# Issuing the two chunks of a batch alternately on the upper and lower 64 rows of TensorE, in the merge of a scan and an attention branch

**Trace summary.** How to read it: one execution, slowest core, us unless ns; L and a number is a source line. 1 busy time by engine, 2 the same in 40 slices (tenths; PEclk the granted TensorE clock), 3 DMA queues, 4 the chain that set the end, 5 groups by cost and what they waited for, 6 DMA issues and landing times. The chain is left out here.

```text
span 1491.8 us, 19927 instructions
## 1 busy us (share of the span) xinstructions
PE 1207.3 (81%) x6200; PEld 402.4 (27%) x6201; DVE 1094.6 (73%) x1993; ACT 1052.7 (71%) x1355; POOL 430.5 (29%) x243
## 2 busy tenths in 40 slices
PE   3688499999999298988788988889888886943992
PEld 1333122222222011111111111111111115933991
DVE  6888499999999277787577876778877772761442
ACT  3667399999999299898788987889888880011230
POOL 0012200000000234554344544344464430107044
PEclk9888555555555589999999999999999996856996
DMA  5369831111110699999999999999999949102233
GB/s 158 113 214 294 270 75 43 40 35 33 43 44 22 164 248 229 245 237 228 228 226 234 234 239 255 225 244 228 242 240 234 239 109 264 39 0 80 69 91 98
DMA packets 109020, 244.53 MB, mean 164 GB/s; under 512 B 19744, under 2 KB 52064, under 8 KB 105568
## 3 DMA queue, kind: packets, MB, share of 16 engines
q1 hardware_dynamic: 101456, 236.62, 61.7%
q0 software_dynamic: 2048, 4.20, 1.0%
q10 hardware_dynamic: 5424, 2.56, 0.7%
HBM read 199.82 MB, written 43.52 MB: 163 GB/s over the span
## 5 line engine op out<-in xcount | busy, mean ns | idle before, releaser
L858 ACT ACTIVATE main_prob<-main_score 128x1024 f32<-128x1024 f32 x512 | 490.1, 1030 | 39.1 <-PE main_score L873 39.0
L836 POOL TENSOR_TENSOR main_state<-main_u,main_b_rows 128x1024 f32<-128x1024 f32 x128 | 315.1, 2462 | 385.1 <-DMA main_u<-u 383.4
L921 DVE TENSOR_TENSOR_SCAN main_state<-main_decay,main_state 128x1024 f32<-128x1024 f32 x128 | 292.4, 2284 | 158.2 <-POOL main_state L836 113.1
L873 PE MATMUL main_score<-q_stack,k_stack 96*128 96x512 bf16 x1024 | 300.1, 397 | 116.1 <-ACT main_prob L858 105.5
L661 ACT ACTIVATE max_over<-max_gap 128x512 f32<-128x512 f32 x512 | 305.3, 597 | 27.7 <-PE max_second L649 20.4
L669 DVE CUSTOM_DVE_ANT_0 max_over<-max_second,max_over 128x512 f32<-128x512 f32 x512 | 313.0, 703 | 3.9 <-ACT max_over L661 3.9
L648 PE MATMUL max_gap<-max_k_max,max_q_max 32*128 32x512 bf16 x512 | 296.4, 580 | 22.0 <-DMA max_k_max<-k_gap_parts 20.5
L649 PE MATMUL max_second<-max_k_max,max_q_max 32*128 32x512 bf16 x512 | 308.1, 603 | 0.0
L886 PE MATMUL main_head_out<-main_prob,main_v_cols 128*32 128x512 f32 x2048 | 283.4, 626 | 0.6 <-ACT main_prob L858 0.6
L928 DVE TENSOR_TENSOR main_state<-main_state,main_c_rows 128x1024 f32<-128x1024 f32 x128 | 202.2, 1579 | 3.3
L850 ACT ACTIVATE main_decay<-main_dt,a_rates 128x1024 f32<-128x1024 f32 x128 | 143.9, 1124 | 75.4 <-DVE main_state L921 48.9
(11 more groups left out here) (153 smaller groups left out, 980.1 us busy)
## 6 DMA issues: line engine op xcount, KB each, us to landing
main_dt<-dt SPq DMA_DIRECT2D x128, 512.0 KB, 11.0
main_u<-u SPq DMA_DIRECT2D x128, 512.0 KB, 10.7
k_stack<-k_parts SPq DMA_DIRECT2D x48, 192.0 KB
q_stack<-q_parts SPq DMA_DIRECT2D x16, 576.0 KB
max_q_max<-q_parts SPq DMA_DIRECT2D x32, 256.0 KB
zgate<-proj_zg SPq DMA_DIRECT2D x8, 512.0 KB, 4.8
xconv<-proj_xc SPq DMA_DIRECT2D x8, 512.0 KB, 5.2
dt<-proj_dt SPq DMA_DIRECT2D x8, 512.0 KB, 4.4
```

Of the source, the lines that this page charges most:

```text
L836: pool.tensor_tensor(state[n % RING][:], u[n % SPREAD][:], b_rows[i // HALVES % 2][:], ALU.mult).then_inc(ub_done, 1)
L858: act.activation(prob[step % PROBS][:, x % 2 * 2:x % 2 * 2 + 2, :], score[x % 2][:], ACT.Exp, scale=SCALE).then_inc(exp_done, 1)
L873: mm = pe.matmul(score[x % 2][:, k, :], k_stack[g][:, h * SEQ + m * P:h * SEQ + (m + 1) * P], q_stack[g][:, h * SEQ + c * HALF:h * SEQ + ( ...
L921: dve.tensor_tensor_scan(h[:], decay[:], h[:], 0.0, ALU.mult, ALU.add).then_inc(scan_done, 1)
```

**Starting point.**

| what | value |
|---|---|
| median of three runs | 1502.79 us |
| the profiled execution, and its span | 1493.53 us, 1491.8 us |
| busy share of the span: PE, PEld, DVE, ACT, POOL | 81%, 27%, 73%, 71%, 29% |
| granted TensorE clock, mean of the span | 0.807 |
| first scan product of the merge starts, last one starts | 1247.0 us, 1305.0 us |
| addition that ends the merge (`logits`) starts | 1326.57 us |
| L1020 MATMUL in the merge | 256 records, 37.2 us busy, mean 311 ns |
| L1020 LDWEIGHTS in the merge | 256 records, 35.5 us busy, mean 222 ns |
| granted clock, 1246 to 1258 / 1258 to 1288 / 1288 to 1325 us | 0.55 / 1.00 / 0.67 to 0.69 |

**Computes.**

```python
x = L0_attn_x
xn = _layernorm(x, axis=-1)
# first branch
y = ys.swapaxes(0, 1)
y = y + x_conv * D_param
y = y * jax.nn.silu(z_branch)
return y @ W_out
# second branch
x = x + _msa(_layernorm(x, ln1_w, ln1_b), w_qkv, w_proj)
x = x + _moe_mlp(_layernorm(x, ln2_w, ln2_b), gate_w, gate_b, w1, w2)
# both
x = x + _L0_attn_ref(xn, ...) + _L0_ffn_ref(xn, ...)
```

**Change tried.** The product of a batch's two chunks is issued at the start of the batch, matmul by matmul in turn: first rows 0 to 63 into `scan[0]`, then rows 64 to 127 into `scan[1]`. The number and the shape of the matmuls stay. The pair waits for the addition of the batch before (`scan_added` of 2b) where each chunk waited for that of two chunks before.

```diff
-            def scan_product(c):
-                if c >= 2:
-                    pe.wait_ge(scan_added, c - 1)
+            def scan_products(b):
+                if b:
+                    pe.wait_ge(scan_added, b * CPB)
                 for t in range(TPC):
-                    b, tile = (c * TPC + t) // TPB, (c * TPC + t) % TPB
-                    own = slice(tile // TPC * SUB_CH, (tile // TPC + 1) * SUB_CH)
                     for q in range(SUBS):
-                        mm = pe.matmul(scan[c % 2][:, t * P:(t + 1) * P], y_gated[own, SUBS * b + q, t * P:(t + 1) * P],
-                                       w_out[own, q, :], start=q == 0, stop=q == SUBS - 1)
-                mm.then_inc(scan_done, 1)
+                        for c in range(CPB):
+                            own = slice(c * SUB_CH, (c + 1) * SUB_CH)
+                            mm = pe.matmul(scan[c][:, t * P:(t + 1) * P], y_gated[own, SUBS * b + q, t * P:(t + 1) * P],
+                                           w_out[own, q, :], start=q == 0, stop=q == SUBS - 1)
+                            if (t, q) == (TPC - 1, SUBS - 1):
+                                mm.then_inc(scan_done, 1)
...
             for c in range(CHUNKS + 2 * CPB):
                 if c < CHUNKS:
-                    scan_product(c)
+                    if c % CPB == 0:
+                        scan_products(c // CPB)
```

**Outcome.** The edit saved 0.74% of the run time.

The changed kernel takes 1490.82 us (median of ten runs) beside 1502.49 us for the kernel before in runs of its own; the ratio is 0.9926, with a 95% interval of 0.9904 to 0.9947. That is 11.7 us less, or between 8.0 and 14.4 us by the interval.

What follows compares the result with a forecast made beforehand. TensorE and VectorE take turns as the merge's limit. Pairing saves 15 to 18 us of TensorE time; waits and VectorE's pace leave about 11, half clock takes back 5 to 8, net 4 to 5: 1498 us, between 1491 and 1506.

Steps and rivals of the forecast that it cites:

- The pairs run together: Merge, scan products: both chunks take about one's time, 3.83 us less per batch at full clock, 15 to 18 us in four.
- The pair's wait for the addition of the batch before: Merge, batch boundaries: TensorE stands still 1.6 us at two or three of three, costing 3 to 5 us.
- the 1.6 us forecast: Merge: TensorE's idle time per boundary, from the end of the attention product, 1268.98, to the end of the addition, 1270.59.
- VectorE's norms and additions set the pace then: Merge, middle batches: VectorE becomes the limit, leaving about 11 us of gain if the clock stays full.
- Half clock gives back 5 to 8 us: Merge: idler TensorE likelier gets half clock; one or two scan pairs and small products slow, leaving 4 to 5 us net.
- The case against a gain: Merge: weight loads don't overlap across halves, nothing gained; waits and more half clock make 1507 us; chance of slower 0.13.

Runs made afterwards that it cites:

- the kernel without alternation: Changed kernel, but all 16 matmuls of one chunk issued before the other chunk's; 1513.53 us (ratio 1.0097), repeated 1516.05 us (1.0110), against the kernel before.

**Why the prediction had the direction and the pairing right, and the size too small.**

The change brought 11.7 us (1502.49 to 1490.82 us). The main cause of the gain is that matmuls on the upper and the lower 64 rows of the array, with their weight loads, run at the same time when they stand next to each other in TensorE's queue. In the changed kernel the 64 records of a batch's two products take 3.84 us at full clock, 60 ns each. With the same order of the stage but one chunk's matmuls after the other's, 64 take 7.07 us (110 ns each); with the banks in turn but both chunks on the upper rows, 7.41 us. So it is neither the order of the stage nor the alternation of the banks.

The forecast went by these steps.

- The pairs run together, and four batches save TensorE 15 to 18 us. That held: the scan products' busy time in the merge fell from 37.2 to 21.2 us, by 16.0. The Trainium skill, page "TensorEngine Tiling (Array Packing)", section "Tiling Modes", says that tiles of 64 rows by 128 columns make two independent ones, which can load weights and multiply in parallel, and its section "Overview" puts the gain at up to 2x. The trace agrees: 7.07 / 3.84 = 1.84, below that bound.

- The pair's wait for the addition of the batch before costs 3 to 5 us at two or three boundaries. TensorE stood still 3.0 and 1.7 us at two of them, 4.7 together. The third was hidden behind transposes and gate products. With free banks for the second and the third batch the waits were gone, and the merge, from VectorE's first addition to its last (`logits`), fell from 59.7 us (57.6 in a second trace) to 56.8; so 0.9 to 2.9 us of the waits reached the end of the merge in the traces, while the whole time does not tell the two kernels apart. The first wait was longer than the 1.6 us forecast, as VectorE also waited 1.6 us for the load of x. The 1.6 us had been read from the first chunk of a batch, 1268.98 to 1270.59 us, not from the second; that changes little, as the second chunk of the batch ahead gives 1.5 us (1263.23 to 1264.75).

- VectorE's norms and additions set the pace then, and about 11 us of gain are left at full clock. The size came out in one execution: nearly the whole middle of the merge of the changed kernel ran at full clock there (mean 0.96), and its stretch from the first scan record to the `logits` was 68.2 us against 79.6 before, 11.4 us less. That TensorE was no longer the limit all through fits: it was busy 46.2 of 48 us in the middle of the merge before, and 34.9 of 44 after.

- Half clock gives back 5 to 8 us of that, as one or two pairs and the small products beside them run slower, so that the net gain is 4 to 5 us. This is the step that failed. It counted on more half clock than before, because TensorE would stand still more. The traces don't show more: the kernel before spent about 10.6 us of the middle of its merge at half clock, with one product at 7.04 us; the changed one spent about 10.6 us there in one trace and 3.4 in the other. Nor is the mean clock of the whole span lower: 0.803 to 0.810 in ten executions of the changed kernel, 0.798 to 0.811 in 38 of the kernel before. The cost that the step put on half clock looks too high as well. In the changed kernel's first trace one later pair took 6.71 us instead of 3.84, with some small products beside it, and the stretch was 69.9 us, only 1.7 us more than in the execution at nearly full clock. These are two single executions, and their first waits differ too, so the 1.7 us are not a clean price of the clock.

- The case against a gain was that weight loads do not overlap across the halves, so that the kernel would get slower. It was drawn from 16 records of the gate product at 122 ns each with only 8 moving columns. It did not come about: loads on the two halves overlap as the matmuls do, with the scan products' load busy time falling from 35.5 to 20.4 us. The gate products use all 128 rows, so they could not show it.

What stays open: the kernel without alternation took 1513.5 and 1516.1 us, 0.97% and 1.1% more than the kernel before, though its merge stretch in two traces was 78.6 and 84.3 us, from 1 below to 4.7 above the 79.6 of before. Both traces are of the fastest execution of their run, 11 to 12 us below the median. The stages ahead of the merge, which are the same code, vary from trace to trace, and no run here tells whether they, or more half clock in the merge, made most executions of that kernel slow. The gain of the change itself does not hang on it: its 11.7 us (8.0 to 14.4), and 15.5 us (1503.85 to 1488.32) when it was measured again, lie beside the 9.7 and 11.4 us read from the merge.

**What to carry to other kernels.**

Where a contraction has only 64 rows and two independent products lie on different halves of the partitions, issue them in turn, matmul by matmul, into two banks; here the pair took 3.84 us instead of 7.07 in sequence. Look for what the pairing couples: both banks are now taken and freed together, and 4.7 us of TensorE's saved time became a wait for them, of which a spare pair of banks gave back 0.9 to 2.9 us in the traces. When you charge a new version for a low clock, first count how long the old version ran at that clock in the same stretch.

**What was not expected of the hardware.**

- The same wait did not always bring half clock. In one trace of the changed kernel TensorE stood still 3.00 us and the next pair took 6.71 us; in the other it stood still 3.71 us, longer, and the next pair took 3.84 us. In the kernel before, TensorE had stood still for only 1.59 and 0.25 us in the 7 us ahead of the product that took 7.04 us. What decides between the two is not shown by these runs.
- On one half of the array, taking two banks in turn was slightly slower than filling one after the other: 7.41 us instead of 7.07 for 64 records at full clock.
- Two executions of the same changed kernel reached the last `y_gated` of the main loop at 1235.71 and 1224.88 us, 10.8 us apart, almost as much as the change is worth. The merge's own stretch was the surer measure: 69.9 and 68.2 us. The spread comes up in the main loop: in all seven traces GpSimd's first state product (L836) started at 509.0 to 510.4 us, and its last at 1207.8 to 1223.5 us. GpSimd's idle time ahead of these, put down to transfers of `main_u`, is 377.4 us in the earliest of them and 397.9 in the latest, and grows in the same order in all seven. That these transfers cause the spread is not shown.
